# Recurrent layers: read-outs added up by adding DMA instead of identity matmuls, one scan per key channel

**Profiler page.** One profiled execution on the slowest core, in us unless ns is written; L12 is line 12 of the kernel. 1 busy time (PEld: TensorE's weight loads), 2 busy tenths in 40 slices (PEclk: granted clock), 3 DMA queues, 4 the chain that ended last, 5 costly groups with the idle time before them and its releaser, 6 DMA issues.

```text
span 1218.5 us, 21056 instructions
## 1 busy us (share of the span) xinstructions
PE 1115.8 (92%) x6736; PEld 854.8 (70%) x6736; DVE 920.1 (76%) x1974; ACT 652.9 (54%) x1616; POOL 335.6 (28%) x438
## 2 busy tenths in 40 slices
PE   6989778988879978988999999999899999999988
PEld 3445336655554433466899999997799999999868
DVE  6467956477873499658799999998778887788962
ACT  4443124376643221144777777775766666666771
POOL 2420000000004310001455555553334344334600
PEclk9999998999989989998999999999999999999999
DMA  6580120200021931212222212210001011020001
GB/s 223 65 109 34 52 78 9 78 36 1 2 70 29 122 136 50 72 45 91 74 68 63 69 60 69 66 38 23 22 28 31 26 34 30 17 69 5 6 1 35
DMA packets 45695, 65.10 MB, mean 53 GB/s; under 512 B 8258, under 2 KB 32324, under 8 KB 44996
## 3 DMA queue, kind: packets, MB, share of 16 engines
q1 hardware_dynamic: 45636, 64.34, 20.9%
HBM read 44.40 MB, written 9.44 MB: 44 GB/s over the span
## 4 chain that ended last, share of the span: by engine, by line
PE 52%; DVE 8%; ACT 2%; issue 2%; POOL 1%; SPq 0%; DMA 0%; DVEq 0%; ACTq 0%
PE bank L826 14%; PE bank L828 14%; PE bank L827 14%; PE bank L896 5%; DVE AR L1448 3%; PE bank L550 2%; DVE AR L1466 1%; PE bank L539 1%; PE bank L867 1%; DVE XNT L281 1%; POOL P L1885 0%; PE bank L305 0%; SPq L448 0%; DVE PB L1691 0%; DVE X L1667 0%
## 5 line engine op out<-in xcount | busy, mean ns | idle before, releaser
L1885 POOL TENSOR_TENSOR P<-P,RI 128x257 f32<-128x257 f32 x256 | 151.9, 616 | 261.2 <-DVE RI L1685 260.7
L1250 ACT ACTIVATE P<-bank,NM 128x257 f32<-128x257 f32 x256 | 119.5, 473 | 92.1 <-DVE NM L1674 89.8
L1822 POOL TENSOR_TENSOR AR<-AR 128x512 f32<-128x512 f32 x8 | 8.2, 1041 | 384.4 <-ACT AR L1037 384.4
L1674 DVE TENSOR_REDUCE NM<-bank 128x1 f32<-128x257 f32 x256 | 96.8, 416 | 4.5 <-PE bank L828 1.6
L539 PE MATMUL bank<-AR,WRK 128*128 128x512 f32 x208 | 96.4, 619 | 3.0 <-ACT AR L1076 2.8
L1679 DVE TENSOR_TENSOR PT3l<-bank,PT3h 128x512 fp32r<-128x512 f32 x128 | 86.4, 675 | 10.1 <-ACT PT3h L1240 10.1
L675 PE MATMUL bank<-AR,CONST 128*128 128x512 f32 x144 | 70.8, 640 | 21.4 <-DVE AR L1466 21.2
L1240 ACT CAST PT3h<-bank 128x512 fp32r<-128x512 f32 x128 | 76.1, 594 | 25.9 <-PE bank L896 25.0
L1667 DVE TENSOR_TENSOR X<-bank,X 128x512 f32<-128x512 f32 x128 | 86.7, 678 | 1.5 <-PE bank L867 1.5
L1448 DVE TENSOR_TENSOR_SCAN AR<-AR,S 128x256 f32<-128x256 f32 x128 | 84.0, 729 | 2.0 <-DVE AR L1466 0.5
L896 PE MATMUL bank<-CONST,P 128*128 128x128 f32 x512 | 77.5, 274 | 3.3 <-POOL P L1885 3.2
(11 more groups left out here) (208 smaller groups left out, 3318.2 us busy)
## 6 DMA issues: line engine op xcount, KB each, us to landing
AR<-AR SPq DMA_DIRECT2D x80, 128.0 KB, 6.5
keys<-AR SPq DMA_DIRECT2D x32, 256.0 KB, 2.0
WQK<-in_w SPq DMA_DIRECT2D x32, 256.0 KB, 2.7
KV<-keys SPq DMA_DIRECT2D x16, 512.0 KB, 3.3
KV<-in_w SPq DMA_DIRECT2D x2, 2048.0 KB, 8.0
WV<-in_wv SPq DMA_DIRECT2D x16, 256.0 KB, 2.6
WO<-in_w SPq DMA_DIRECT2D x32, 128.0 KB, 2.0
WRK<-in_wrk SPq DMA_DIRECT2D x1, 3200.0 KB, 12.3
```

What stands on the lines that cost most here:

```text
L1250: nc.scalar.activation(P3[:, s % 2, tt, 0:T + 1], banks[tt][:, 0:T + 1], ACT.Exp, bias=NM3[:, s % 2, tt:tt + 1], accum_out=RS3[:, s % 2, t ...
L1674: nc.vector.tensor_reduce(NM3[:, s % 2, tt:tt + 1], banks[tt][:, 0:T + 1], AX_X, ALU.max, negate=True).then_inc(s3_max, 1)
L1885: nc.gpsimd.tensor_tensor(P3[:, s % 2, tt, 0:T + 1], P3[:, s % 2, tt, 0:T + 1], RI3[:, s % 2, tt:tt + 1].to_broadcast([P, T + 1]), ALU.mul ...
```

**Timings so far.**

- time, median of 3: 1224.81 us
- profiled execution, its own time: 1220.26 us
- its span: 1218.5 us
- granted TensorE clock, mean: 0.975
- busy PE / DVE / ACT / POOL: 1115.8 / 920.1 / 652.9 / 335.6 us

**Reference program.**

```python
def _L2_xattn_ref(x, state, ...):                 # the same form as layer 0
    ...
    w = exp(-exp(time_decay + tanh(x5[:, :, 1] @ decay_w1) @ decay_w2)).reshape(b, l, H, S)   # H = 32, S = 8
    r, k, v = (x5[..] @ W.T).reshape(b, l, H, S)
    g = silu(x5[:, :, 4] @ Wg.T)
    def step(s, rkvw):
        r_t, k_t, v_t, w_t = rkvw
        a = k_t[:, :, :, None] * v_t[:, :, None, :]
        out = einsum('bhk,bhkd->bhd', r_t, u * a + s)
        return (a + w_t[:, :, :, None] * s, out)
    _, outs = jax.lax.scan(step, s0, (r, k, v, w))
    a4 = outs.reshape(b, l, H, S)                 # centre, variance, norm per head of 8
    ...
    x = x + att * g @ Wo.T
    ...
```

**Modification.** The read-out of step 0 is written straight into the sum AS. The read-outs of steps 1 to 6 and the bonus term are added to it by seven DMA transfers that GpSimd issues and that add at their destination, each after the one before. The sum is moved by eight DMA moves; the last read-out is moved by eight of its own into a second tile, ATT7, and TensorE centres the two into one bank. The eight scans of a step become one over 2048 elements: the start state is put into the first column of AK, the decay is laid out by ScalarE in a tile WREP with a zero at each start, and the product is shifted by one. The key parts are spread over the steps by a table. In the attentions the copy of the bias column becomes a reduction over one element, later in VectorE's order.

```diff
+KEY_STEPS = ((0, 0, 3, 3, 3, 3, 2, 2), (2,) * 8)
...
 # SyncE
-                sp.wait_ge(att_out, 4 * (li + 1))
+                for k in range(S - 1):
+                    store_keys(key_parts(li, k))
+                sp.wait_ge(summed, 16 * SUMS * (li + 1))
                 for b in range(B):
                     for c in range(C):
                         p0 = 32 * b + 16 * c
-                        sp.dma_start(ATT[:, 4 * c + b, :], AS[p0:p0 + 16, :, :]).then_inc(moved[f"a{b // 2}"], 16)
+                        sp.dma_start(ATT[:, 4 * c + b, :], AS[p0:p0 + 16, :, :]).then_inc(moved["sum"], 16)
+                sp.wait_ge(read_out, 8 * (li + 1))
+                for b in range(B):
+                    for c in range(C):
+                        p0 = 32 * b + 16 * c
+                        sp.dma_start(ATT7[:, 4 * c + b, :], MK[(S - 1) % 2][p0:p0 + 16, :, :]
+                                     ).then_inc(moved[f"a{b // 2}"], 16)
+                store_keys(key_parts(li, S - 1))
...
 # TensorE
-                    for q in range(4):
...
-                        last = nc.tensor.matmul(banks[q][:, :], IDENT, src[:, 2 * q:2 * q + 2, :],
-                                                start=(n == 0), stop=(n == 8), skip_group_check=True)
-                    last.then_inc(summed, 1)
...
+                    nc.tensor.matmul(banks[4 + q][:, :], CENTER, ATT[:, 4 * c + 2 * hf:4 * c + 2 * hf + 2, :],
+                                     start=True, stop=False, skip_group_check=True)
...
+                    nc.tensor.matmul(banks[4 + q][:, :], CENTER, ATT7[:, 4 * c + 2 * hf:4 * c + 2 * hf + 2, :],
+                                     start=False, stop=True, skip_group_check=True).then_inc(centered, 1)
...
 # ScalarE
+                def scan_inputs(k):
+
+                    if k == 0:
+                        act.wait_ge(mix_scaled, 20 * (li + 1))
+                        act.wait_ge(x5_ready, 20 * (li + 1))
+                        act.wait_ge(moved["w"], 128 * (li + 1))
+                    else:
+                        act.wait_ge(scanned, 8 * li + k)
+                    nc.scalar.copy(AK[:, :, 0], S0[:, S * k:S * k + S]).then_inc(scan_in, 1)
+                    nc.scalar.copy(WREP[:, :, 1:T], WS[:, k, 0:T - 1].unsqueeze(1).to_broadcast([P, S, T - 1])
+                                   ).then_inc(scan_in, 1)
...
+                scan_inputs(0)
                 if li == 0:
                     context_rows()
                 act.wait_ge(moved["k"], 128 * (li + 1))
                 act.wait_ge(moved["v"], 128 * (li + 1))
                 act.wait_ge(moved["r"], 128 * (li + 1))
-                first_state(0)
...
+                scan_inputs(1)
+                if li == 1:
                     bias_rows(0, 3)
                 for k in range(1, S):
-                    act.wait_ge(read_out, 8 * li + k)
-                    first_state(k)
+                    if k + 1 < S:
+                        scan_inputs(k + 1)
+                    if li == 0 and k == 1:
+                        for pair in range(4):
+                            audio_values(pair)
...
 # VectorE
                 def scan(k):
-                    for d in range(S):
-                        nc.vector.tensor_tensor_scan(SS[:, d, 1:T + 1], WS[:, k, :], AK[:, d, :],
-                                                     S0[:, S * k + d:S * k + d + 1], ALU.mult,
-                                                     ALU.add).then_inc(scanned, 1)
+                    dve.wait_ge(scan_in, 2 * (8 * li + k + 1))
+                    nc.vector.tensor_tensor_scan(slot(5), slot(3), slot(1), EPSC[:, 0:1], ALU.mult,
+                                                 ALU.add).then_inc(scanned, 1)
...
                 def readout(k):
-                    dve.wait_ge(scanned, 64 * li + 8 * (k + 1))
-                    dve.wait_ge(state0, 8 * li + k + 1)
-                    if k >= 2:
-                        dve.wait_ge(summed, 9 * li + k - 1)
-                    nc.vector.tensor_tensor(MK[k % 2], SS[:, :, 0:T],
+                    dve.wait_ge(scanned, 8 * li + k + 1)
+                    if k >= 3:
+                        dve.wait_ge(summed, 16 * (SUMS * li + k - 2 + (k == 7)))
+                    nc.vector.tensor_tensor(MK[k % 2] if k else AS, SS,
...
             def keep_bias(I, s, a):
...
-                dve.wait_ge(p3_scaled, 16 * I + 2 * s + 2)
-                nc.vector.tensor_scalar(PB[:, 2 * b:2 * b + 2, bass.ds(h, 1)], P3[:, s % 2, :, T:T + 1], 1.0,
-                                        None, ALU.mult).then_inc(p3_bias, 1)
+                nc.vector.tensor_reduce(PB[:, 2 * b:2 * b + 2, bass.ds(h, 1)].squeeze(2), P3[:, s % 2, :, T:T + 1], AX_X,
+                                        ALU.max).then_inc(p3_bias, 1)
...
 # GpSimd
+            def sum_readouts(li):
+
+                for n, k in enumerate((1, 2, 3, 4, "bonus", 5, 6)):
+                    if k == "bonus":
+                        pool.wait_ge(bonus_ready, li + 1)
+                        src = T1
+                    else:
+                        pool.wait_ge(read_out, 8 * li + k + 1)
+                        src = MK[k % 2]
+                    if li + n:
+                        pool.wait_ge(summed, 16 * (SUMS * li + n))
+                    nc.gpsimd.dma_start(AS, src, accum_op=ALU.add).then_inc(summed, 16)
```

More of the change, by code:

```diff
@@ L43 @@
 QUARTERS = (0, 2, 1, 3)
-PER_STEP = 2
-KEYS_A = PER_STEP * S
+KEYS_A = 16
+SUMS = S - 1
+KEY_STEPS = ((0, 0, 3, 3, 3, 3, 2, 2), (2,) * 8)
 def build_program(nc, x_in, ctx_in, mask_in, prev_in, s0_in, const_in, wrk_in, vec_in, veca_in,
@@ L181, in build_program @@
         G2 = fm(13)
-        RK, T1, GB = fm(4), fm(3), fm(3)
+        RK, T1, GB = fm(4), fm(4), fm(3)
         AK = fm(1)
         MK = [fm(8), fm(0)]
-        SS = AR[:, 5 * 2048:5 * 2048 + 2056].rearrange("p (d t) -> p d t", d=S)
+        SS = fm(5)
+        WREP = fm(3)
         KST = AR[:, 5 * 2048 + 2064:5 * 2048 + 4112].rearrange("p (n t) -> p n t", n=4)
@@ L188, in build_program @@
         KRAW = KV1[:, 1, :].rearrange("p (r t) -> p r t", r=2)
-        AS, ATT, SQ, SD, YT = (fm(i) for i in (4, 9, 10, 11, 12))
+        AS = XNT[:, :, :]
+        ATT, ATT7, SQ, SD, YT = (fm(i) for i in (9, 10, 1, 11, 12))
         XK, XR, KK, KK2, RR, FT1 = (fm(i) for i in (12, 3, 4, 5, 6, 13))
@@ L196, in build_program, with key_parts @@
         kd = nc.dram_tensor("keys_1", (H3, P, NTOK), F32, kind="Internal").ap()
+        def key_parts(li, k):
+            first = KEYS_A * li + sum(KEY_STEPS[li][:k])
+            return range(first, first + KEY_STEPS[li][k])
         banks = [stack.enter_context(nc.psum_tensor(f"bank{i}", [P, 512], F32)) for i in range(8)]
@@ L214, in build_program @@
             sem(n) for n in ("proj_ready", "proj_out", "decay_e", "gate_th", "g_ready"))
-        moved = {n: sem(f"moved_{n}") for n in ("w", "k", "v", "r", "a0", "a1")}
-        coef_ru, coef_rk, coef_sum, coef_ready, bonus_ready, state0, outer_dve, scanned, read_out, summed = (
-            sem(n) for n in ("coef_ru", "coef_rk", "coef_sum", "coef_ready", "bonus_ready", "state0", "outer_dve",
+        moved = {n: sem(f"moved_{n}") for n in ("w", "k", "v", "r", "sum", "a0", "a1")}
+        coef_ru, coef_rk, coef_sum, coef_ready, bonus_ready, scan_in, outer_dve, scanned, read_out, summed = (
+            sem(n) for n in ("coef_ru", "coef_rk", "coef_sum", "coef_ready", "bonus_ready", "scan_in", "outer_dve",
                              "scanned", "read_out", "summed"))
-        att_out, centered, squared, gvar, glog, ginv, gate_offset, gscaled, y_ready, wo_ready = (
-            sem(n) for n in ("att_out", "centered", "squared", "gvar", "glog", "ginv", "gate_offset", "gscaled", "y_ready",
+        centered, squared, gvar, glog, ginv, gate_offset, gscaled, y_ready, wo_ready = (
+            sem(n) for n in ("centered", "squared", "gvar", "glog", "ginv", "gate_offset", "gscaled", "y_ready",
                              "wo_ready"))
@@ L439, in rwkv_moves, with store_keys @@
                     load_output_bias(0)
-                for n in range(KEYS_A * li, KEYS_A * (li + 1)):
-                    sp.wait_ge(k_staged, n + 1)
-                    sp.dma_start(kd[n // 2, :, (n % 2) * HALF:(n % 2 + 1) * HALF], KST[:, n % 4, :]).then_inc(k_stored[n % 4], 16)
-                sp.wait_ge(att_out, 4 * (li + 1))
+                def store_keys(parts):
+                    for n in parts:
+                        sp.wait_ge(k_staged, n + 1)
+                        sp.dma_start(kd[n // 2, :, (n % 2) * HALF:(n % 2 + 1) * HALF], KST[:, n % 4, :]
+                                     ).then_inc(k_stored[n % 4], 16)
+                for k in range(S - 1):
+                    store_keys(key_parts(li, k))
+                sp.wait_ge(summed, 16 * SUMS * (li + 1))
                 for b in range(B):
@@ L595, in key_part @@
                 for c in range(C):
```

(75 more changed lines are left out.)

**Predicted.** It took VectorE to set the pace in the recurrent layers and TensorE in the attentions. Savings of 8 us from the first layer's stall, 3 us from the attention and near nothing elsewhere gave 1214 us, range 1199 to 1231.

**Outcome.** The edit hardly moved the run time (-0.48%).

The kernel after takes 1218.66 us (median of 6 runs, 1217.85 to 1219.49), against 1224.89 us before (6 runs, 1221.95 to 1226.33): a ratio of 0.9952, 95% interval 0.9937 to 0.9966, so 4 to 8 us less. So the two traces are compared stretch by stretch, not by their ends.

The account below looks back on a forecast made before the run.

Parts of the forecast that it names:

- the single scan: Recurrent layers: one scan of 2048 elements takes 4.6 us against 5.25 for eight, saving 5.5 us per layer.
- the stall: First recurrent layer: VectorE's 8.26 us wait for ScalarE's start state, stuck behind the audio work, goes away.
- the late start: Recurrent layers: the first scan must wait for ScalarE to fill the decay tile, losing 5.5 us per layer.
- The tail: Last read-out to second half of the centring: stays near 17 us with adding transfers at 7 us, 13.5 at 6.
- The attention: Attention layers: TensorE is busy all the time, so VectorE's cheaper bias-column copy is worth about 3 us.
- The other side: Layer tails: adding transfers take 10 us, tails grow some 12 us each, about 1238 us; chance of slower 0.24.

**Why the prediction was right, and which term was too small.**

**The main cause.** The kernel became some 6 us faster because ScalarE's small copy of the start state for step 1 of the first recurrent layer no longer stands behind the audio tiles, which a later attention needs. VectorE had idled 8.26 us there and now idles none. Moving that one copy in the kernel before gave 1217.16 us (0.9958 of before), as much as the whole change (1218.66 us, 0.9952). In the kernel after, putting four audio tiles back ahead of that copy and of the decay tile cost 9.3 us by the medians, 1227.96 us, and some 12 us by the ratios to the kernel before. What the change is named for, sums by adding DMA and the single scan, brought nothing clear of the noise on balance; for the sums that follows by subtraction, as no run took them alone. The prediction had the stall as its largest term, at 8 us, and that stands.

**The single scan and the late start nearly cancel, as predicted.** A scan of 2048 elements was estimated at 4.6 us and measured 4.48 us, against 5.25 us for eight of 256: 0.77 us less in each of eight steps, 6.2 us per layer. Each layer's first scan was said to lose 5.5 us to ScalarE's filling of the decay tile, and idled 4.94 and 5.50 us. (The prediction wrote 5.5 us for both; its own rows give 5.3 us saved and 6.0 us lost.) With the eight scans put back the kernel took 1219.17 us, not to be told from 1218.66. The estimate took twice the outer product's 2.29 us. The Trainium skill, "DVE: opcode table, instruction layouts, handler registers and perf-mode slots", section "Datapath and trigger behaviour", says that the built-in scan runs at half throughput; the trace agrees, with 4.48 against 2.29 us for as many elements.

**The tail was the step that was mis-sized.** The tail is the time from a layer's last read-out on. The prediction took 7 us for an adding transfer and let the tail stay as it was. The transfers did land in 7.2 us (6.9 to 8.9), but the sum left out the hand-over of some 0.5 us between two of them, and one of the last four took 8.86 us: four of 7 us make 28 us, and the four took 32.0 us from the end of step 4's read-out, at 477.29, to 509.25. That was 5.1 us behind the last read-out, and that read-out itself waited 1.84 us for one of them, a wait that the sum did not hold. From the last read-out to the first addition to X the layers lost 2.4 and 2.9 us, and 1.93 and 1.84 us in the waits: about 9 us for which nothing had been put in. Not all of the lengthening is the adds': in the second layer the second half of the centring came 1.3 us later after the last read-out than before (18.7 against 17.4 us), and the other 1.6 us lie behind that point, where eight products now stand, those of the last read-out, and four stood before. The second layer, which had no stall to lose, became 3.4 us longer. With the last three adds of each layer left out the kernel took 1202.12 us, 16.5 us less than the kernel after by the medians and some 14 us by the ratios, so the last links of the chain were still dear.

**Why the time still came out near.** Of the 9 us, some 3 came back: without the waits for an add, the steps of the two layers came out 9.8 and 1.3 us shorter, against the 8.26 us and the nothing that were forecast. The forecast did not foresee that; the total lay some 5 us off (1214 against 1218.66), and without it the miss would have been some 8 us. That much of the agreement is luck.

**What the Trainium skill would have given for the transfer.** The Trainium skill, "DMA: Bandwidth & Descriptors", section "Anatomy of one DMA — SWDGE (gpsimd) path", has 2.0 us plus the bytes at 436 GB/s for a transfer that GpSimd issues; that is an estimated 4.4 us for 1 MB, and with it the adds, by this estimate, would have ended ahead of the last read-out. The trace does not agree for a transfer that adds: none landed in under 6.9 us.

**The attention was nearly right.** It was put at 3 us because TensorE bounds it, with no sum behind the 3. The new copy of the bias column cut VectorE's time by 52 us, and alone it gave 0.9986 of the time before (0.9971 to 1.0001), between nothing and 3.5 us. From the second layer's end to the end of the kernel the traces of before and after differ by 3.0 us, that of the copy alone by 0.1 us. Over all the traces that stretch took 682.1 and 683.4 us with the old copy and 679.7 to 683.3 us with the new (five traces), so a gain below 3 us cannot be told from the runs' spread.

**The other side.** The way to a slower kernel was adds of 10 us. Its mechanism was there, the four last adds as the path to each layer's end; at 7 to 9 us each, the longer tails and the waits took back 9 us, where adds of 10 us were to take 24.

**What to carry to other kernels.**

Look for small copies that stand in an engine's order behind work that no one waits for: moving one of 0.2 us was worth as much here as the whole change with its rewrite of the reduction. A sum moved from TensorE to a chain of transfers frees an engine that was not the bound, and its price is set at the end of the stage, where the last links have nothing to hide behind: count how many links fall due after the last product, each with its hand-over. And when an edit shortens each step but makes its first input later, work out both before calling it a gain.

**What the runs showed of the hardware.**

With the identity products gone TensorE idled between key parts (the products for the keys of the later attention), and its granted clock was lower. Busy time in the steps of the two recurrent layers after (us busy and instructions of PE, PEld, DVE, ACT, POOL, then granted clock, DMA share, GB/s):

```profile
72.00:171.00 99.00, 61.48 (x161) 32.23 (x159) 80.30 (x34) 43.58 (x69) 8.00 (x9) 0.84 0.64 137
...
420.00:510.00 90.00, 62.85 (x150) 27.52 (x148) 78.02 (x33) 30.90 (x47) 9.63 (x9) 0.81 0.68 164
```

Before, the clock was 0.97 and 0.94 in these stretches. The key parts' 128 products, the same ones, took 593 ns on average before and 735 ns after (up to 1222), 57.6 and 73.5 us of busy time. So of the 70.8 us of identity products that went, 15.9 us came back as slower key parts. The chain of waits at the end of the second layer, as far as it was read (475 us on), holds none of them. But it holds the eight products that centre the sum: TensorE had idled 8.17 us before them, its granted clock was 0.50, the lower of its two levels, from 517.6 to 520.0, and the eight took 5.32 us, where the next eight took 3.43 us with the clock at 1.00. That is some 2 us of the tail.

A copy of two columns, 128 x 2, took VectorE 558 ns on average as a multiplication by one and 147 ns as a reduction over one element, the operands being the same. The multiplication's times lay between 149 and 1244 ns, so its shortest is the reduction's; the reduction also stands at a later place in VectorE's order, and no run changed the one without the other:

```profile
L1691 DVE TENSOR_SCALAR PB<-P x128: 149/488/1244, 591.9 to 1152.9; 128x2 f32 x96, 128x2 f32<-128x2 f32 x32
```
